# A four-layer graph network on 12,500 nodes: operands moved to PSUM in the second pass, two copies moved between engines

## What was changed

Three parts.

1. In the second pass both accumulators of a group lie in one PSUM bank (columns 0 to 79 and 128 to 207) instead of in two. Bank 7, then free, holds the row of numbers that `select` compares with (before: the bf16 copy IOB in SBUF) and the edge directions of the two half blocks that `messages1` multiplies by (before: ybuf in SBUF). VectorE copies the directions there, 128 x 48 at a time, once in two groups.
2. In the stage behind the second pass GpSimd copies the normalised rows into A1; before, ScalarE did.
3. In the stage behind the fourth pass (`conv_rows(4)`) ScalarE takes the projected sums out of PSUM times the inverse root of the in-degree, 128 columns at a time; before, VectorE did it in one instruction of 512 columns. The last stage, behind the fifth pass, runs the same two functions with k = 5 and is changed in the same way.

```diff
@@ PSUM views
+        y_p = BANK[7][:, P:P + 3 * IT].rearrange("p (h t c) -> p h t c", h=2, c=3)
@@ gpsimd
+            def keep_rows(u, s):
+                pool.wait_ge(hrow_ok, units_before(2, HROWS) + u + 3)
+                apart(pool)
+                pool.tensor_copy(A1[:, ds(UN * u, UN)], hrow[:, turn_slot(2, s)].rearrange("p b f -> p (b f)")).then_inc(keep_ok, 1)
+
             for p in range(5):
+                if p == 2:
+                    each_unit(pool, keep_rows)
@@ scalar, stage_sums(k)
-                each_unit(act, copy)
+                def scale_rows(u, s):
+                    s = slot(k, s)
+                    act.wait_ge(projected, units_before(k, SUMS) + u + 3)
+                    act.wait_ge(row_ok, units_before(k, ROWS) + u + 1)
+                    for b in range(UB):
+                        last = nc.scalar.activation(hT[:, s, b, :], BANK[s][:, P * b:P * b + P], ACT.Copy,
+                                                    scale=DEG[:, 1, ds(UB * u + b, 1)])
+                    last.then_inc(added, 1)
+
+                if k < 4:
+                    each_unit(act, copy)
+                else:
+                    act.wait_ge(s_inv, 1)
+                    ahead(act, 1, copy, scale_rows)
@@ scalar, transposed_rows
                 def rows(u, s):
+                    if k == 2:
+                        act.wait_ge(keep_ok, u + 1)
                     h_rows(k, u, s)
-                    if k == 2:
-                        act.wait_ge(hrow_ok, units_before(k, HROWS) + u + 3)
-                        nc.scalar.activation(A1[:, ds(UN * u, UN)], hrow[:, turn_slot(k, s)].rearrange("p b f -> p (b f)"),
-                                             ACT.Copy).then_inc(keep_ok, 1)
@@ vector, select
-                numbers = IOB if p == 1 else iota_p
-                eq = v.tensor_tensor(at, numbers[:, 0:W].unsqueeze(1).to_broadcast([P, GT, W]),
+                eq = v.tensor_tensor(at, iota_p[:, 0:W].unsqueeze(1).to_broadcast([P, GT, W]),
@@ vector, accumulate
-                    v.tensor_tensor(part, part, BANK[6 + j % 2][:, 0:W], ALU.add)
+                    v.tensor_tensor(part, part, BANK[4 + j % 2][:, P:P + W], ALU.add)
@@ vector, messages1
-                y = ybuf[:, h, t0:t0 + 4, :].unsqueeze(3).to_broadcast([P, 4, 3, 32])
+                y = y_p[:, h, t0:t0 + 4, :].unsqueeze(3).to_broadcast([P, 4, 3, 32])
@@ vector, second pass
+            step(v.tensor_copy(iota_p, IOB[:, :]))
...
                         if j % 2 == 0:
                             v.wait_ge(y_in[j // 2], 16 * (n + 1))
+                            v.wait_ge(msg_ok[0], 8 * n + 4 * (j // 2) + 4)
+                            v.tensor_copy(y_p[:, j // 2], ybuf[:, j // 2]).then_inc(y_kept, 1)
+                            v.wait_ge(y_kept, 2 * n + j // 2 + 1)
@@ vector, conv_rows
-                    v.wait_ge(projected, units_before(k, SUMS) + u + 3)
-                    v.tensor_tensor(t, BANK[s][:, :].rearrange("p (b f) -> p b f", b=UB),
-                                    DEG[:, 1, ds(UB * u, UB)].unsqueeze(2).to_broadcast([P, UB, FEAT]), ALU.mult)\
-                     .then_inc(added, 1)
                     v.wait_ge(added, units_before(k, SUMS) + u + 3)
@@ vector, behind the fourth pass
             invert_roots(1)
+            v.sem_inc(s_inv, 1)
@@ tensor, sums1
-                        last = mm(BANK[4 + 2 * a + j % 2][:, 0:W], msg1[:, s, t, 128 * a:128 * a + 128],
-                                  sel[:, j % 2, 4 * s + t, :], start=(s == 0 and t == 0), stop=(s == 1 and t == 3))
+                        last = mm(BANK[4 + j % 2][:, P * a:P * a + W], msg1[:, s, t, 128 * a:128 * a + 128],
+                                  sel[:, j % 2, 4 * s + t, :], start=(s == 0 and t == 0 and a == 0),
+                                  stop=(s == 1 and t == 3 and a == 1))
```

More of the change, by code:

```diff
@@ L249, in gnn_kernel @@
         emb_in = sem("emb_in")
+        y_kept = sem("y_kept")
         y_in = [sem(f"y_in{h}") for h in range(2)]
@@ L274, in gnn_kernel @@
         made0, row0_a, row0_v = sem("made0"), sem("row0_a"), sem("row0_v")
-        normed, scaled, affine, keep_ok = sem("normed"), sem("scaled"), sem("affine"), sem("keep_ok")
+        normed, scaled, affine, keep_ok, s_inv = (
+            sem(n) for n in ("normed", "scaled", "affine", "keep_ok", "s_inv"))
         fin = sem("fin")
@@ L285, in gnn_kernel @@
                    (prod_ok, 2), (rank_ok, 1), (rt_ok, 1), (rank_mm, 2), (rows_mm, 4), (m_cp, 2), (idx_ok, 2),
-                   (cell_mm, 4), (cell_add, 2)]
+                   (cell_mm, 4), (cell_add, 2), (keep_ok, 2)]
         credits += [(s, 1) for s in moved + row_out + [y_out, emb_out, emb_ok]]
@@ L1201, in _ @@
                 v.wait_ge(row_out[s], stored(3, s))
-            v.wait_ge(keep_ok, UNITS)
+            v.wait_ge(keep_ok, UNITS + 2)
             nq = scatter_rounds(v)
```

## The program it belongs to

```python
h = jnp.maximum(_layernorm(x), 0.0)                       # before each layer
x = x + _L0_gnn_ref(h, ...)   # agg[rel, dst] += h[src] * ew ; out = sum_r agg[r] @ W[r]
# layer 1: messages from a small MLP of the edge length and from the direction Y1
Y1 = SQ3 * rhat
w = (h @ mlp_w2 + mlp_b2).reshape(-1, 4, MUL)
ss = xs[senders]; vv = xv[senders]
m0 = w[:, 0] * ss
m1 = w[:, 1][:, :, None] * ss[:, :, None] * Y1[:, None, :]
m2 = w[:, 2][:, :, None] * vv
m3 = w[:, 3] * (jnp.einsum('emc,ec->em', vv, Y1) / SQ3)
msg = segment_sum(concat(m0, m3, m1, m2), receivers)      # then projected, added to x
x = x + _L2_gnn_ref(h, ...)   # per-edge MLP of edge_attr_128 times Wxh[src]; layernorm(h + agg)
# layer 3: two graph convolutions
m = (h * norm_src[:, None])[src]
agg = zeros.at[dst].add(m) * norm_dst[:, None]
h = relu(agg @ W + b) + features
```

## The kernel as it stood

| | before |
|---|---|
| median time of 3 runs | 10911.08 us (10898.07 to 10917.42) |
| the profiled execution: its own time | 10902.62 us |
| its span in the trace | 10900.5 us |
| mean granted TensorE clock | 0.702 |
| GpSimd (POOL) busy | 7601.9 us, 70% |
| TensorE (PE) busy | 7238.8 us, 66% |
| VectorE (DVE) busy | 4707.8 us, 43% |
| ScalarE (ACT) busy | 1489.3 us, 14% |

### One profiled run, no edit

One profiled execution on the slowest core, in us unless ns is written; L12 is line 12 of the kernel. 1 busy time (PEld: TensorE's weight loads), 2 busy tenths in 40 slices (PEclk: granted clock), 3 DMA queues, 4 the chain that ended last, 5 costly groups with the idle time before them and its releaser, 6 DMA issues.

```text
span 10900.5 us, 142599 instructions
## 1 busy us (share of the span) xinstructions
PE 7238.8 (66%) x40894; PEld 5908.5 (54%) x40894; DVE 4707.8 (43%) x10760; ACT 1489.3 (14%) x2477; POOL 7601.9 (70%) x7855
## 2 busy tenths in 40 slices
PE   6788888878888888778889883444444443333334
PEld 3555555557777777667777772444444433333333
DVE  5555555565555555545555556333333341110012
ACT  3111111131111111422222222000000000000000
POOL 0777777757777777377777770777777757777775
PEclk9666666678888888889999996555555555555555
DMA  6222222222222223346666653111111121111112
GB/s 242 62 62 62 62 61 61 62 70 75 76 75 76 76 74 79 89 146 190 191 188 195 192 189 100 53 53 53 53 53 53 53 57 53 53 53 53 53 53 64
DMA packets 663435, 971.26 MB, mean 89 GB/s; under 512 B 275916, under 2 KB 470796, under 8 KB 663150
## 3 DMA queue, kind: packets, MB, share of 16 engines
q0 software_dynamic: 251008, 515.91, 16.1%
q1 hardware_dynamic: 412224, 453.38, 14.3%
q10 hardware_dynamic: 144, 1.32, 0.0%
HBM read 729.64 MB, written 240.34 MB: 89 GB/s over the span
## 4 chain that ended last, share of the span: by engine, by line
POOL 50%; issue 21%; PE 16%; DMA 6%; DVE 5%; DVEq 1%; POOLq 1%; ACT 1%; ACTq 0%; SPq 0%
POOL WORK L597 45%; PE BANK L1536 5%; POOL cells L557 5%; DMA WORK<-tab,IDX 3%; PE BANK L1680 3%; PE BANK L1668 2%; PE BANK L1658 1%; PE BANK L1650 1%; DMA cells<-WORK,IDX 1%; PE BANK L1490 1%; PE BANK L1491 1%; DMA tab<-WORK 1%; PE BANK L1505 1%; DMA A<-cells 1%; DVE A L1223 0%
## 5 line engine op out<-in xcount | busy, mean ns | idle before, releaser
L597 POOL DMA_INDIRECT WORK<-tab,IDX x6272 | 5993.0, 956 | 2275.9 <-issue 2170.1
L1536 PE MATMUL BANK<-WORK 128*128 128x80 f32 x9408 | 2069.6, 411 | 2477.6 <-DMA WORK<-tab,IDX 2477.5
L1536 PEld LDWEIGHTS BANK<-WORK 128*128 128x128 f32 x9408 | 1957.5, 317 | 2712.1 <-issue 2221.9
L557 POOL DMA_INDIRECT cells<-WORK,IDX x1568 | 1551.4, 989 | 503.2 <-issue 464.8
L977 DVE TENSOR_TENSOR A<-A,BANK 128x80 f32 x784 | 185.3, 236 | 2670.1 <-PE BANK L1536 2562.0
L1610 PEld LDWEIGHTS BANK<-WORK 128*128 128x128 f32 x6272 | 844.2, 211 | 486.5 <-DVE WORK L1163 321.4
L1610 PE MATMUL BANK<-WORK 128*128 128x80 f32 x6272 | 845.2, 293 | 239.1 <-DVE WORK L1163 236.4
L1589 PE MATMUL BANK<-B2S,ONES 128*128 128x128 bf16 x3136 | 711.9, 227 | 0.0
L1668 PE MATMUL BANK<-A 80*128 80x128 f32 x3136 | 478.2, 300 | 269.6 <-DVE A L1223 269.6
L1658 PEld LDWEIGHTS BANK<-R,A 128*128 128x128 f32 x3136 | 527.3, 199 | 227.9 <-issue 211.1
L1598 PE MATMUL BANK<-R,WORK 128*128 128x128 f32 x3136 | 618.7, 322 | 0.0
(11 more groups left out here) (220 smaller groups left out, 8986.6 us busy)
## 6 DMA issues: line engine op xcount, KB each, us to landing
A<-cells SPq DMA_DIRECT2D x140, 975.0 KB
WORK<-tab,IDX POOLq DMA_INDIRECT x6272, 2.5
A<-in_rbf SPq DMA_DIRECT2D x196, 512.0 KB
tab<-WORK SPq DMA_DIRECT2D x100, 512.0 KB, 2.6
cells<-WORK SPq DMA_DIRECT2D x50, 780.0 KB
A<-drow_d SPq DMA_DIRECT2D x196, 160.0 KB
tab<-WORK SPq DMA_DIRECT2D x100, 256.0 KB, 2.3
cells<-WORK,IDX POOLq DMA_INDIRECT x1568
```

Of the source, the lines that this page charges most:

```text
L557: pool.indirect_dma_start(cells, bass.IndirectOffsetOnAxis(IDX[:, j // 2, c:c + 1], 0), ring2[:, j, t, :], None).then_inc(rows_out[j], 16)
L597: pool.indirect_dma_start(ring[:, j, t, :], None, tabs[p], bass.IndirectOffsetOnAxis(IDX[:, j // 2, c:c + 1], 0))\
L1536: last = mm(BANK[4 + j % 2][:, 0:W], ring[:, j, t, :], sel[:, j % 2, t, :], start=(t == 0), stop=(t == GT - 1))
```

## Timing with the edit

The kernel now needs 0.85% less time.

| | before | after |
|---|---|---|
| median of 4 runs each | 10914.25 us | 10824.65 us (10808.91 to 10828.5) |
| ratio, 95% interval | | 0.9915 (0.9902 to 0.9928) |
| the profiled execution, its own time | 10902.62 us | 10808.91 us |
| its span | 10900.5 us | 10806.8 us |

The time fell by 89.6 us, 0.85%. The profiled execution after is the fastest of its four. From the page of the kernel after: the span, the busy time of the engines, the lines of the chain that ended last, and the gathers (busy us, mean ns of one | idle before).

The account below looks back on a forecast made before the run. The prediction took GpSimd's gathers to bound the second pass. Its terms, 36 + 15 + 16 - 3 = 64 us, taken from 10911 us gave 10847 us, between 10822 and 10880.

Parts of the forecast that it names:

- main cause: Second pass: GpSimd's gathers are slowed by VectorE's SBUF-only instructions, 975 ns each against 944 in the fourth pass.
- 15 behind it: Stage behind the second pass: without ScalarE's copy of 0.63 us in each of 25 units, minus 15 us.
- 16 behind the fourth pass: Stage behind the fourth pass: VectorE's product of 0.68 us leaves a unit of 3.09 us, minus 16 us.
- a loss of 3 in the last stage: Stage behind the fifth pass: ScalarE's 2.2 us a unit become the pace, 3 us added.
- The first term: Second pass: PSUM operands for the compare and the products take 36 us off.
- three quarters of the excess: Second pass: of the gathers' excess, 31 ns x 1568 = 49 us, 36 us should go; only the adds stay.
- Nearly as the one behind the first pass: Stage behind the second pass: without ScalarE's copy it should run nearly like the stage behind the first pass, minus 15 us.
- One way to end slower: Second pass and last two stages: 36 us stay away, both stages lose 20 us, 15 gained: 10936 us; chance of slower 0.04.
- two conditions: ScalarE's 128-column scaled PSUM reads take twice 0.40 us, and any VectorE write to SBUF delays gathers: 10936 us.

## Looking back

### Why the prediction was right in its main cause and wrong in two terms

The time fell by 89.6 us (ratio 0.9915, 0.9902 to 0.9928), to 10824.65 us. Foreseen were 64 us, from four terms: 36 in the second pass, 15 behind it, 16 behind the fourth pass, and a loss of 3 in the last stage. The gain lies just beyond the 89 us that the fast end of the stated range allowed (10822 from 10911 us). Two of these terms failed, the first and the last; they were off by 8.5 and 15.6 us. In the two traced executions the four stretches gained 44.5, 16.0, 15.6 and 12.6 us, and all others together 5.0.

**Main cause, foreseen: gathers of the second pass are no longer held up by VectorE.** GpSimd's gathers bound the pass, and each took 976 ns on the mean before, 947 after; between them lie 477.5 us in each of the eight traced kernels. The pass fell from 2007.4 to 1962.9 us. With the numbers and the directions read from SBUF again, and all else of the change kept, the pass took 2018.4 us and the whole kernel 10863.9. With the PSUM operands and the shared accumulator bank alone put into the kernel before, the pass took 1964.5 us. In the fifth pass, which the change leaves alone, reading the compare's row from SBUF raised the pass from 1966.5 to 1983.2 us, by 49 gathers that started inside a compare. So what counts is whether a VectorE instruction reads both its operands from SBUF, and the accumulators' bank is only what made the room.

The Trainium skill, "SBUF — State Buffer", sections "Who interferes with whom" and "Summary: rules for kernel authors", says that such an instruction contends with a GpSimd instruction that reads SBUF and not with one that only writes it, and that the second of the two to issue is blocked until the first has finished: by that rule a gather, which takes its indices from IDX in SBUF, waits for the end of a VectorE instruction that began before it. The traces agree so far: a gather that started in a compare ended 0.82 us behind it, and one that started ahead of a compare took its 0.94 us. GpSimd's memset, whose row names no input, ran 3.5 us beside VectorE's 13.48 us instruction, and neither got longer (10.76 and 13.48 us, as without the other). By the same rule a compare that starts inside a gather would be held up as well. That was not seen, and the measurement decides: of the 196 compares in the fifth pass, 191 started inside a gather, 0.19 to 0.94 us behind its start, and took 0.82 us, as the five others did. So a gather does not hold VectorE up for its whole 0.94 us; its first 0.19 us no compare of that pass tried.

**The first term's size was missed: 36 us foreseen, 44.5 measured.** The step was "three quarters of the excess": the excess of 49 us was shared out by the busy time of the instructions that read SBUF alone, with the two adds of each half left over as a quarter. After the change only the adds are left, and the mean gather is 947 ns against 944 over the fourth pass: they cost some 4 ns x 1568 = 6 us, not 13. In the trace before it was no more: the gathers that started inside an add cost 5.5 us there, inside a product 31.2 and inside the compare 13.4. An add takes 0.28 us; a gather is held up only if it starts inside one, and then only to its end, less the 0.1 us that it runs free. So a short instruction costs less than its share of busy time. Shares by busy time fail for another reason too: with the compare alone back in SBUF the pass took 25.5 us more, with the directions alone 44.8, with both 55.5.

**Last stage: a loss of 3 us foreseen, a gain of 12.6 measured.** The step put ScalarE's four scaled reads of PSUM at 0.40 us each, from its Relu with bias and scale out of SBUF, so that ScalarE would pace a unit at 2.2 us. Four of them take 1.14 us together, and with the copy of 0.65 a unit takes 1.6 to 1.8 us; with VectorE's three instructions it took about 2.2. The stage fell from 70.4 to 57.8 us, and with the division put back on VectorE in this stage alone it took 70.5. This is the largest single miss, 15.6 us.

**Stage behind the second pass: 15 us foreseen, 16.0 measured.** ScalarE's copies of 0.63 us had set the pace, a unit every 2.3 us; GpSimd makes them in 0.61 us each beside it, and a unit takes 1.6. Without this part the stage took 159.1 us, with it 143.6. "Nearly as the one behind the first pass" holds for that pace (84 instructions, 21 units, in 33.30 us there) and not for the stage, which stays 35 us longer than the 108.2 us behind the first pass.

**Stage behind the fourth pass: 16 us foreseen, 15.6 measured.** VectorE's product of 0.68 us left a full engine: a unit went from 3.09 to 2.37 us.

**Not foreseen and not settled: 6 us in the third pass.** It took 2029.0 and 2031.8 us in the two kernels in which ScalarE copies the kept rows, and 2020.8 to 2023.8 in the six in which GpSimd does. Half of its scatters took 969 ns or less in the two and 958 to 959 in the six; no trace line names the reason. The stage behind the third pass wanders between 253 and 270 us with the granted clock, and the first part of the change alone gained 32 us on the medians, not the 43 that its pass gained in the trace.

**One way to end slower was named,** with two conditions: ScalarE's scaled reads of PSUM at twice 0.40 us, and gathers delayed by any VectorE write to SBUF. The first fell by the 1.14 us for four. The second fell too: after the change compare and products still write as much to SBUF, and the 161 gathers that had a compare running 0.1 us after their start took 944 ns on the mean.

### What to carry to other kernels

Where GpSimd's indirect DMAs set the pace, look on their timeline for the longer ones and at what VectorE started ahead of them: if that reads two operands from SBUF, moving one operand, even a small constant, into PSUM takes the delay away. Short instructions cost less than their share of VectorE's busy time, so count the gathers that start inside each. Give an instruction that moves to another engine the duration that this engine shows for the same form and operand, and take it as a range where no row has that form. Here the same delay still stands elsewhere: at the start of the fifth pass a gather takes 10.54 us in place of 0.94, behind one VectorE instruction over the whole of X and A1. No run tried to move it.

### What the runs showed of the hardware

- A delayed gather does not run slower, it starts its work late: it ends 0.82 to 0.84 us behind the end of the VectorE instruction that held it up, whether that took 0.82 us or 13.48 (8782.52 + 10.54 is 0.83 behind 8778.75 + 13.48). Alone it takes 0.94, so only about its first 0.1 us is free of the contact. VectorE is not held up in turn: 191 compares that started inside a gather took 0.82 us each.
- The delays of several such instructions don't add up: 25.5 and 44.8 us alone, 55.5 together.
- ScalarE's scaled Copy of 128 columns from PSUM took 1.14 us for four, its Relu with bias and scale from SBUF 1.6 us for four (84 in 33.30 us).
- GpSimd's copy of 128x512 float32 within SBUF took 0.61 us, about as long as ScalarE's 0.63, beside a VectorE that read PSUM.
